# A gated transformer stack on one core: the first stage reordered, its z-scores on ScalarE, and the next stage's first tile made inside it

### Which function is being tuned?

```python
def _L0_xattn_ref(p, k_v, W_k, b_k, ln_gamma, ln_beta):      # p = layernorm(x)
    kv = k_v @ W_k.T + b_k
    out = jnp.einsum('bij,bjd->bid', p, kv)
    sim = jnp.einsum('bid,bjd->bij', out, kv) * 512 ** (-0.5)
    mu, var = jnp.mean(sim, axis=-1, keepdims=True), jnp.var(sim, axis=-1, keepdims=True)
    sim = (sim - mu) * jax.lax.rsqrt(var + 1e-6) * ln_gamma + ln_beta
    return jax.nn.softmax(sim, axis=-1)

def _L0_ffn_ref(x, w_norm, w_gv, w_out):                     # x = layernorm(x)
    # _bitlinear(x, w): rows of x rounded to 8 bits by their largest magnitude,
    # w rounded to -1, 0, 1 by its mean magnitude, then x @ w.T
    h = x * jax.lax.rsqrt(jnp.mean(x * x, axis=-1, keepdims=True) + 1e-5) * w_norm
    value, gate = jnp.split(_bitlinear(h, w_gv), 2, axis=-1)
    return x + _bitlinear(value * jax.nn.silu(gate), w_out)

x = x + jnp.tanh(g_xattn[0]) * _L0_xattn_ref(_layernorm(x), ctx_512, ...)
x = x + jnp.tanh(g_ffn[0]) * _L0_ffn_ref(_layernorm(x), ...)
# second layer: grouped attention, then a mixture of 16 experts (top 2) and shared experts
...
```

### What was edited?

In the first stage ScalarE makes the z-scores (similarity times 1/deviation plus a shift) from PSUM; VectorE then multiplies by gamma, and one instruction adds beta with the sign turned and takes the row minimum, so the exponential reads with scale -1. Contexts are loaded batch by batch between the tokens of the batches, on the same queue, and the first weight chunk ahead of the last contexts; the waits on the small parameters are split. The orders of all engines' queues in the stage are rewritten. The first tile of the second stage is made in the first stage, up to half of its wide product, and one of the two `wout` chunks is cut there; statistics of the other 12 tiles are gathered in the second stage's second and third steps. The load of `whole` is split in two, and its first part waits for nothing in the second stage. `mean_square`, `factors` and `scales` are the functions of before, moved out and given their tiles. In the diff a line of "..." marks what is left out.

```diff
-            for b in range(B):
+            def tokens(b):
                 sp.dma_start(k.X[:, TB * b:TB * (b + 1), :],
                              io.x[b].rearrange("(k p) d -> p k d", p=P)).then_inc(s_x[b], 16)
-            sp.wait_ge(s_small, 112)
-            for i in range(GV):
+            def weights(i):
                 sp.dma_start(raw[:, i, :], io.w_gvT[i * P:(i + 1) * P, :]).then_inc(s_w[i], 16)
+            tokens(0)
+            sp.dma_start(ctxT[:, 0, :], io.ctxT[0]).then_inc(s_first, 16)
+            tokens(1)
+            sp.dma_start(ctxT[:, 1, :], io.ctxT[1]).then_inc(s_ctx1, 16)
+            tokens(2)
+            weights(0)
+            for b in (2, 3):
+                sp.dma_start(ctxT[:, b, :], io.ctxT[b]).then_inc(s_ctx23, 16)
+            tokens(3)
+            for i in range(1, GV):
+                weights(i)
             for i in range(NCH - GV):
-                sp.wait_ge(s_cut, i + 1)
...
+            def sim_rstd(b):
+                pool.wait_ge(s_norm, 3 * b + VARIANCE)
+                pool.tensor_tensor(r2[:], vpe2[:], k.mhalf[:, 0:TB], ALU.pow).then_inc(s_norm, 1)
+            token_rstd(0)
+            token_rstd(1)
+            token_rstd(2)
+            sim_rstd(0)
+            token_rstd(3)
+            sim_rstd(1)
+            sim_rstd(2)
+            pool.wait_ge(s_tile, VAR)
+            pool.tensor_tensor(k.rstd[:, first], k.vpe[:, first], k.mhalf[:, first], ALU.pow).then_inc(s_tile, 1)
+            pool.wait_ge(s_tile, SQUARE)
+            pool.tensor_tensor(k.rms[:, first], k.ms[:, first], k.mhalf[:, first], ALU.pow).then_inc(s_tile, 1)
+            sim_rstd(3)
...
+            def keys(b):
+                if b == 1:
+                    pe.wait_ge(s_ctx1, 16)
+                if b == 2:
+                    pe.wait_ge(s_ctx23, 32)
...
+            def first_tile():
+                pe.wait_ge(s_z, TB * B)
+                pe.wait_ge(s_tile, HQ)
+                for j in range(DC):
+                    last = nc.tensor.transpose(hT[:, j, :], hq[:, j * P:(j + 1) * P], k.identb[:])
+                last.then_inc(s_tile, 1)
+                total(slice(GV, NCH), B)
+                pe.wait_ge(s_tile, HQT)
+                pe.wait_ge(s_cut, 2 * GV)
+                for n in range(2):
+                    for half in (1, 0):
+                        at = half * HID + n * D
+                        for j in range(DC):
+                            last = nc.tensor.matmul(k.psG[2 * n + 1 - half][:], k.hqT[:, 0, j, :], k.wgv[:, j, at:at + D],
+                                                    start=(j == 0), stop=(j == DC - 1))
+                last.then_inc(s_tile, 1)
+                pe.wait_ge(s_tile, WIDE)
...
+            pe.wait_ge(s_first, 64)
             pe.wait_ge(s_id, 3)
-            pe.wait_ge(s_ones, 1)
+            keys(0)
             queries(0)
-            for b in range(1, B):
-                if b == B - 1:
-                    total(slice(0, GV), B - 1)
-                queries(b)
-                similarities(b - 1)
-            similarities(B - 1)
-            total(slice(GV, NCH), B)
+            keys(1)
+            similarities(0)
+            queries(1)
+            similarities(1)
+            keys(2)
+            queries(2)
+            similarities(2)
+            keys(3)
+            queries(3)
+            total(slice(0, GV), B)
+            similarities(3)
+            pe.wait_ge(s_scale, 2)
+            first_tile()
...
+            def normed(b):
+                act.wait_ge(s_norm, 3 * b + SHIFT)
+                for i in range(TB):
+                    act.activation(prob[:, i, :], psS[i][:], ACT.Identity, scale=rs2[:, i:i + 1],
+                                   bias=nm[:, i:i + 1]).then_inc(s_z, 1)
             def exps(b):
                 for i in range(TB):
                     act.wait_ge(s_lin, TB * b + i + 1)
-                    act.activation(prob[:, i, :], prob[:, i, :], ACT.Exp, bias=nmax[:, i:i + 1],
+                    act.activation(prob[:, i, :], prob[:, i, :], ACT.Exp, scale=-1.0, bias=nmax[:, i:i + 1],
                                    accum_out=rsum[:, i:i + 1]).then_inc(s_e, 1)
...
+            act.dma_start(WkT[:], io.WkT).then_inc(s_first, 16)
+            act.dma_start(bk[:], io.b_k.rearrange("(p a) -> p a", a=1)).then_inc(s_first, 16)
+            act.dma_start(bkrow[:], io.b_k.partition_broadcast(P)).then_inc(s_first, 16)
...
-            act.wait_ge(s_small, 112)
+            act.wait_ge(s_first, 64)
+            keys(0)
+            queries_read(0)
+            keys(1)
+            magnitudes((0,))
+            act.wait_ge(s_small, 80)
             act.activation(k.gates[:], k.gates[:], ACT.Tanh).then_inc(s_gate, 1)
-            queries(0)
-            queries_read(0)
-            queries(1)
-            magnitudes((0,))
             queries_read(1)
-            magnitudes((1,))
-            queries(2)
+            normed(0)
+            keys(2)
             exps(0)
             queries_read(2)
-            magnitudes((2, 3))
-            queries(3)
+            magnitudes((1,))
+            normed(1)
+            magnitudes((2,))
             exps(1)
+            keys(3)
+            magnitudes((3,))
             queries_read(3)
-            act.wait_ge(s_id0, 6)
-            rounded((0, 1, 2, 3))
+            normed(2)
+            act.wait_ge(s_id0, 7)
+            rounded((0,))
             exps(2)
-            magnitudes((4, 5))
+            rounded((1, 2))
+            normed(3)
+            rounded((3,))
+            magnitudes((4,))
+            act.wait_ge(s_tile, H_SCALE)
+            act.activation(hw, hw, ACT.Identity, scale=k.sc[:, 0:1], bias=k.round[:, 0:1]).then_inc(s_tile, 1)
+            magnitudes((5,))
+            act.wait_ge(s_tile, HQT_PS)
+            act.activation(k.hqT[:, 0], hT, ACT.Copy).then_inc(s_tile, 1)
+            rounded((4,))
             exps(3)
-            rounded((4, 5))
+            act.activation(bk[:], bk[:], ACT.Silu)
+            rounded((5,))
...
             link = Chain(dve, s_dve)
             def token_stats(b):
-                dve.wait_ge(s_x[b], 16)
...
+                dve.tensor_scalar(vpe2[:], mv2[:, :, 1], SIM_SCALE ** 2, SIM_EPS, ALU.mult, ALU.add).then_inc(s_norm, 1)
+            def shifts(b):
+                dve.wait_ge(s_norm, 3 * b + RSTD)
                 link(dve.tensor_scalar(rs2[:], r2[:], SIM_SCALE, None, ALU.mult))
-                for i in range(TB):
-                    dve.scalar_tensor_tensor(prob[:, i, :], psS[i][:], mv2[:, i, 0:1], gamma[:],
-                                             ALU.subtract, ALU.mult).then_inc(s_sim_read, 1)
-                for i in range(TB):
-                    dve.wait_ge(s_sim_read, TB * b + i + 1)
-                    last = dve.scalar_tensor_tensor(prob[:, i, :], prob[:, i, :], rs2[:, i:i + 1], beta[:], ALU.mult, ALU.add)
-                link(last)
-                for i in range(TB):
-                    dve.tensor_reduce(nmax[:, i:i + 1], prob[:, i, :], AX.X, ALU.max, negate=True).then_inc(s_lin, 1)
+                dve.scalar_tensor_tensor(nm[:], mv2[:, :, 0], -1.0, rs2[:], ALU.mult, ALU.mult).then_inc(s_norm, 1)
+            def weighted(b, i):
+                dve.wait_ge(s_z, TB * b + i + 1)
+                dve.tensor_tensor(prob[:, i, :], prob[:, i, :], gamma[:], ALU.mult).then_inc(s_zg, 1)
+            def biased(b, i):
+                dve.wait_ge(s_zg, TB * b + i + 1)
+                dve.tensor_tensor_reduce(prob[:, i, :], prob[:, i, :], beta[:], -1.0, 3.0e38, ALU.add, ALU.min,
+                                         nmax[:, i:i + 1]).then_inc(s_lin, 1)
+            def logits(b):
+                weighted(b, 0)
+                weighted(b, 1)
+                biased(b, 0)
+                weighted(b, 2)
+                biased(b, 1)
+                weighted(b, 3)
+                biased(b, 2)
+                biased(b, 3)
...
+            def stats_again(b):
                 for i in range(TB):
                     dve.bn_stats(k.st[:, TB * b + i, :], k.X[:, TB * b + i, :])
...
+            def cut(i):
+                dve.wait_ge(s_mag, i + 1)
+                dve.tensor_scalar(wq[i], raw[:, i % GV, :], ROUND, 1.0, ALU.subtract, ALU.min).then_inc(s_cut, 1)
+                dve.wait_ge(s_cut, 2 * i + 1)
+                dve.tensor_scalar(wq[i], wq[i], -1.0, None, ALU.max).then_inc(s_cut, 1)
             token_stats(0)
+            operands(0)
             token_stats(1)
-            operands(0)
+            dve.wait_ge(s_first, 64)
+            values(0)
             operands(1)
             token_stats(2)
+            values(1)
+            similarity_stats(0)
+            shifts(0)
+            operands(2)
             token_stats(3)
+            dve.wait_ge(s_small, 80)
+            logits(0)
+            values(2)
+            similarity_stats(1)
             dve.wait_ge(s_gate, 1)
-            for b in range(B):
-                similarity_stats(b)
-                if b:
```

(188 more changed lines are left out.)

107 lines of the change are left out of this document (30 added, 77 removed).

### Where does the old version spend its time?

The page is one execution under the profiler, slowest core; times in us unless marked ns, Lnnn a source line. Parts: engine busy times, 40 slices in busy tenths (PEclk is TensorE's granted clock), DMA queues, the critical chain, the costliest instruction groups (busy, mean ns, idle before and its releaser), DMA issues. The chain is left out here.

```text
span 1241.5 us, 21303 instructions
## 1 busy us (share of the span) xinstructions
PE 1004.9 (81%) x7294; PEld 545.6 (44%) x7295; DVE 670.0 (54%) x1261; ACT 600.0 (48%) x1020; POOL 638.9 (51%) x647
## 2 busy tenths in 40 slices
PE   4660289999958988799999999979898999989910
PEld 2330144444424554555555555443344555545500
DVE  3999588888756976645665562346411111111125
ACT  1773468888746996766665656121201222212200
POOL 1100202333214996979687689633715360898255
PEclk9975599999966999889989999979989999989955
DMA  8303051111149920201020002432956573989258
GB/s 305 164 0 135 0 247 42 61 41 61 41 83 390 387 64 2 52 25 16 1 69 2 1 19 51 141 79 74 296 169 166 158 224 84 273 249 267 74 160 262
DMA packets 130776, 153.22 MB, mean 123 GB/s; under 512 B 82000, under 2 KB 87888, under 8 KB 129808
## 3 DMA queue, kind: packets, MB, share of 16 engines
q1 hardware_dynamic: 111040, 97.08, 25.5%
q0 software_dynamic: 12224, 42.74, 10.4%
q10 hardware_dynamic: 7440, 12.46, 2.8%
HBM read 81.71 MB, written 55.85 MB: 111 GB/s over the span
## 5 line engine op out<-in xcount | busy, mean ns | idle before, releaser
L1601 DVE TENSOR_REDUCE mid_mx<-mid_psM 128x1 f32<-128x512 f32 x256 | 168.1, 683 | 40.4 <-PE mid_psM L986 38.8
L1439 ACT ACTIVATE routed_place<-mid_psS 128x512 f32<-128x512 f32 x256 | 148.2, 600 | 63.8 <-PE mid_psS L997 62.7
L1301 POOL TENSOR_TENSOR routed_place<-routed_place 128x512 bf16<-128x512 f32 x161 | 169.3, 1080 | 6.1 <-ACT routed_place L1439 6.1
L1868 POOL TENSOR_TENSOR routed_place<-routed_place 128x3840 bf16<-128x3840 f32 (+1 forms) x22 | 107.3, 4888 | 35.1 <-DMA routed_place<-in_w2T 35.0
L551 PE MATMUL ffn_psG<-first_wgv,ffn_hqT 128*128 128x512 bf16 x512 | 118.2, 385 | 1.4 <-ACT ffn_hqT L607 1.4
L2073 DVE TENSOR_TENSOR moe_hT<-moe_psH,moe_hT 128x256 bf16<-128x256 f32 x40 | 17.0, 425 | 184.1 <-ACT moe_hT L2039 184.1
L986 PE MATMUL mid_psM<-mid_KT,routed_place 96*128 96x512 bf16 x256 | 105.2, 413 | 9.7 <-DVE mid_mx L1601 5.9
L997 PE MATMUL mid_psS<-routed_place,mid_KT 98*128 98x512 bf16 x256 | 101.3, 400 | 4.3 <-ACT routed_place L1439 3.5
L1973 PE MATMUL moe_psA<-routed_place,routed_xin 128*128 x480 | 84.6, 327 | 12.6 <-POOL routed_place L1870 5.8
L1993 PE MATMUL moe_psY<-routed_place,moe_hT 128*128 x360 | 88.6, 390 | 2.5 <-DVE moe_hT L2074 2.5
L2045 ACT ACTIVATE moe_y<-moe_psY 128x512 f32<-128x512 f32 x40 | 23.9, 597 | 136.7 <-PE moe_psY L1993 136.7
(11 more groups left out here) (273 smaller groups left out, 2113.1 us busy)
## 6 DMA issues: line engine op xcount, KB each, us to landing
tokens_sorted<-mid_hT SPq DMA_DIRECT2D x12, 1024.0 KB, 13.3
experts_out<-moe_y ACTq DMA_DIRECT2D x40, 256.0 KB, 2.2
routed_place<-in_w1T POOLq DMA_DIRECT2D x12, 704.0 KB, 5.7
routed_place<-in_w3T POOLq DMA_DIRECT2D x12, 704.0 KB, 6.8
first_raw<-in_w_gvT SPq DMA_DIRECT2D x4, 2048.0 KB, 15.1
experts_out<-mid_hT SPq DMA_DIRECT2D x8, 1024.0 KB, 13.3
first_raw<-in_whole SPq DMA_DIRECT2D x1, 7440.0 KB, 20.5
routed_place<-in_w2T POOLq DMA_DIRECT2D x12, 512.0 KB, 7.7
```

Of the source, the lines that this page charges most:

```text
L1301: pool.tensor_tensor(E_lo[n % 3][:, c0:c1], E[n % 3][:, c0:c1], E_hi[n % 3][:, c0:c1], ALU.subtract).then_inc(s_elp, 1)
L1439: act.activation(E[n % 3][:, j * CH:(j + 1) * CH], psS[q % 3][:], ACT.Exp, scale=HEAD_SCALE).then_inc(s_e, 1)
L1601: dve.tensor_reduce(mx[:, G % 2, h, i:i + 1], psM[n % 2][:], AX.X, ALU.max, negate=True).then_inc(s_mx, 1)
L1868: last = eng.tensor_tensor(r.wlo[:, slot, at], r.w[:, slot, at], r.whi[:, slot, at], ALU.subtract)
```

### What were the times without the change?

| | kernel before |
|---|---|
| median of 3 runs | 1245.35 us |
| profiled execution, device time | 1243.12 us |
| its span | 1241.5 us |
| busy: TensorE, VectorE, ScalarE, GpSimd | 1004.9, 670.0, 600.0, 638.9 us |
| VectorE busy from 50 to 130 us | 75.2 of 80 us |
| ScalarE busy from 50 to 130 us | 50.8 of 80 us |
| TensorE busy from 200 to 250 us | 48.6 of 50 us |

### What did the forecast say?

VectorE was taken to bound the first stage, with early savings reaching the end almost whole. Terms 11.7 + 7 + 18.8 - 7 - 5 = 25 us, less 2 us for hand-offs, gave 1222 us, range 1211 to 1233 us.

### Did it help?

Faster: a run takes 2.2% less time than it did.

| | before | after |
|---|---|---|
| median | 1244.53 us (4 runs) | 1215.82 us (4 runs, 1215.0 to 1216.76) |
| span of the profiled execution | 1241.5 us | 1214.7 us |
| VectorE's last first-stage instruction ends | 130.13 us | 122.12 us |
| first product with w_out starts (the pipeline of the second stage is full) | 170.40 us | 142.46 us |
| second-to-last product with w_out starts | 337.58 us | 309.31 us |

The kernel became 2.25% faster: the ratio of the times is 0.9775 (95% interval 0.9752 to 0.9797), 28.7 us by the medians. The lead is 8.0 us when VectorE finishes the first stage, 27.9 us when the second stage's pipeline is full, 28.3 us near its end, and 26.8 us at the end of the span. So all of it is made in the first 143 us; of the 28.3 us, 1.5 us are lost again in the later stages.

The account below looks back on a forecast made before the run.

Parts of the forecast that it names:

- What bounds the kernel there: First stage: VectorE sets the pace, busy 75.2 of 80 us; savings in the first 150 us reach the end almost whole.
- Less VectorE work per similarity tile: First stage: three VectorE instructions become one multiplication and one fused add-and-minimum, 16 x 0.73 = 11.7 us less.
- Earlier start: Start of first stage: contexts and parameters loaded by need, first values and similarities about 10 us earlier, perhaps 7 us remaining.
- The latency of the first operand: Start of second stage: the 14.8 us making its first operand, with engines nearly idle before the wide product, goes.
- The exposed second operand: Second stage, after the barrier: the second tile's operand is now exposed, about 5 us against the change.
- the 4 us taken for the first half of the product: Handover to second stage: about 4 us of the first wide product go along with the first operand's latency.
- The first stage takes on about 7 us of VectorE: First stage: it takes on the first tile and one weight cut, about 7 us of VectorE against the change.
- The sum: Whole change: 11.7 + 7 + 18.8 - 7 - 5 = 25 us saved, before 2 us taken off.
- new hand-offs: Engine queues: 2 us taken off the sum for the queues' new hand-offs.
- The opposing case: First stage: VectorE waits behind ScalarE's fixed queue, second stage's other tiles start later; about 1252 us; slower given 0.04.

### Why was the prediction right, and which of its terms were off?

The kernel was forecast at 1222 us, in a range of 1211 to 1233 us, and took 1215.8 us, 28.7 us less than before. **The main cause is that the first tile of the second stage is now made inside the first stage, in a first stage that was shortened enough to take it in.** From VectorE's last instruction of the first stage to the first product with w_out it took 40.27 us and takes 20.34 us: 19.9 us of the 27.9 us by which that product starts earlier. The other 8.0 us are a shorter first stage, although it holds more. Both halves are needed, and they weigh about the same. With the second stage put back as it was, and the new first stage kept, the handover took 39.2 us, that product started 15.7 us later and the kernel took 1233.3 us. With the first tile kept, but the z-scores and the loads as before, the handover took 20.6 us, the product started 16.3 us later and the kernel took 1235.9 us.

- **What bounds the kernel there.** The forecast was that VectorE sets the pace of the first stage and that what is saved ahead of 150 us reaches the end almost whole. The first held while the first tile was in the stage: with the z-scores back on VectorE it was busy 11.3 us more and the stage ended 9.9 us later; with the addition and the maximum as two instructions it was busy 9.9 us more and the stage ended 9.8 us later. The second held for the kernel after, where 26.8 of the 27.9 us are still there at the end of the span. It was no rule: with only the first tile's half of the change, 7.4 of 11.6 us were left, with only the first stage's half 8.2 of 12.3 us. No run shows what the later stages do with the rest.
- **Less VectorE work per similarity tile: 11.7 us.** Right, and slightly large. The two new instructions take 686 ns each, against 691 and 746 ns in the estimate, but an accumulator read of 84 ns comes with the fused one. With the z-scores back on VectorE the kernel took 1228.3 us, with the z-scores on ScalarE but the addition and the maximum as two instructions again 1227.3 us, and the stage ended at the same time in both, 9.8 to 9.9 us later. So the term is the fusion, not the offload: ScalarE's 16 z-scores alone take no instruction off VectorE.
- **Earlier start: 10 us earlier, 7 us left.** Right in what it left, and a little large in the start. The first similarities are read at 30.46 instead of 39.08 us, 8.6 us earlier. With the loads and first waits of before put back, the stage ended 6.7 us later and the kernel took 1222.2 us.
- **The latency of the first operand: 14.8 us.** Right to the tenth as a stretch of the timeline: the wide product's first half and all that leads to it no longer lie behind the barrier.
- **The exposed second operand: 5 us against.** This step failed. It charged the change for a wait that never grew: TensorE is idle 0.69 us ahead of the second tile's product, before and after alike, because VectorE and ScalarE make the second operand while TensorE is at the second half of the first product. With the 4 us taken for the first half of the product (3.5 us in the timelines), the forecast had 14.8 + 4 - 5 = 13.8 us for the handover; it measures 19.9 us. A wait of 1.6 us at the barrier for ScalarE's last rounding, which the sum had not counted, went as well.
- **The first stage takes on about 7 us of VectorE.** Near: 7.9 us of busy time and a wait of 2.5 us for ScalarE's rounding. Its price depends on what else is in the stage. In the old, longer first stage it made the end 8.0 us later (138.15 against 130.13 us, the new order of the queues included); in the shortened one only 3.2 us (122.12 against 118.91 us). There VectorE, with the tile taken out, waited 5.8 us for the total of the last weight magnitudes and 1.8 us for exponentials. In the shortened stage the work stands where VectorE would have been idle.
- **The sum.** The terms add up to 25.5 us, where the forecast wrote 25, less 2 us for new hand-offs. Those of the first stage came to 11.7 + 7 - 7 - 2 = 9.7 us less; the stage became 8.0 us shorter, and the runs give nearly that: 16.0 us from the fusion and the loads together, less 8.0 us for the first tile. The handover was forecast 6.1 us too small and the first stage 1.7 us too large, so part of the agreement is that the two misses have opposite signs.
- **The opposing case.** The forecast named a kernel of 1252 us if VectorE waited behind ScalarE's queue. A part of such waiting exists: without the first tile the stage is 11.2 us shorter than before, where the fusion (9.9 us) and the loads (6.7 us) would give 16.6 us if VectorE's work alone set its end. What ends last there is a chain: the load of w_out, for which ScalarE is idle 4.04 us, two passes of 3.6 us for the magnitudes, the total, a rounding of 3.8 us, and the exponentials. With the first tile in the stage this chain mostly runs beside VectorE's work: VectorE waits 0.9 us for totals.

### What carries over to other kernels?

When one stage ends in a barrier and the next begins with a long chain of small steps, make the first tile of the next in the last stretch of the first: here it took 19.9 us out of the handover. What the moved work costs depends on the slack of the busy engine: 7.9 us of VectorE's work cost 3.2 us in a stage where VectorE would have waited for a load and for ScalarE, and 8.0 us in one where it was the limit. An operation moved to another engine gained here only because an instruction of the busy one disappeared with it; count the instructions of the busy engine, before and after. When a latency is taken out, look in the trace whether the next operand really gets exposed before charging for it: compare the idle time ahead of the product that follows.

### What did the runs show of the hardware and the kernel that was not expected?

- The fused add and minimum over 128x512 runs as a custom instruction of 686 ns with a separate accumulator read of 84 ns, as quick as a plain multiplication (686 ns), where the old scalar_tensor_tensor took 746 ns.
- VectorE waits 7.34 us, until 26.86 us, for the third batch's tokens, which were there already. By the trace their load was issued at 3.61 us and landed 14.3 us later, at about 17.9 us, before VectorE was free for them at 19.5 us. By the code VectorE waits for a semaphore value of 32, which the loads of the third and the fourth batch reach together; the fourth was issued at 8.25 us behind a weight chunk of 2048 KB and two contexts, and landed 18.6 us later, at 26.85 us. The Trainium skill, "DMA: Bandwidth & Descriptors", section "Queues, rings and completion order", says that descriptors are consumed in ring order on each DMA engine; the late landing of the fourth agrees. With the tokens ahead of the weights again the wait was gone, but the contexts and parameters came later, so no run shows what a semaphore for each batch would give.
- ScalarE's table load takes 1.28 us in both kernels; it stood in the second stage at 146.83 us before, beside the first product, and now stands in the first stage at 114.66 us. The Trainium skill, "ScalarE: Activation LUTs", section "What ACT_TABLE_LOAD costs", measures 1283 ns; the trace agrees.
